# The order of weight preparation on VectorE and of the weight transfers in a two-layer mixture-of-experts kernel

## The diff under test

In the tile that is an expert's first, VectorE now multiplies `mid`, turns the next up weight, adds up the tile before, makes the low part of down, and only then takes the low part of `m`; before, `m`'s low part and the sums came first, and both next weights were turned behind the low part of down. The next gate weight is turned in the expert's second tile, after its `mid` (a third look into `switch` finds that tile; in an expert of one tile it stays in that tile). In every tile the sums now come ahead of `m`'s low part. ScalarE makes down's high part ahead of `m`'s in a first tile. On the DMA queue the store of the turned down weights goes ahead of the load of the next gate weight, and the load of the next but one up weight ahead of the load of down.

```diff
--- before.py
+++ after.py
@@ -516,6 +516,7 @@
                 link(nc.vector.tensor_tensor(same[:, 1:TILES], te[:, 1:TILES], te[:, 0:TILES - 1], ALU.is_equal))
                 link(nc.vector.scalar_tensor_tensor(same[:, 1:TILES], same[:, 1:TILES], float(OLD), te[:, 1:TILES],
                                                     ALU.mult, ALU.max))
+                link(nc.vector.memset(same[:, 0:1], 0.0))
                 link(nc.vector.tensor_copy(self.switch, same[SWITCH_AT:W, :]))
 
                 dve.wait_ge(slots_done, 1)
@@ -661,16 +662,26 @@
 
                 pairs(eng, first, last, lambda t: when(eng, used > t.n - 1, lambda: body(t)))
 
-            def by_switch(eng, t, body):
+            def by_switch(eng, t, body, third=False):
 
                 if isinstance(t.n, int) and t.n == 0:
                     e_next = switch_at(eng, 1)
                     when(eng, e_next < E, lambda: body(e_next, 0), lambda: body(None, 0))
                     return
                 e_next, e_down = switch_at(eng, t.n + 1), switch_at(eng, t.n)
+                if not third:
+                    when(eng, e_next < E,
+                         lambda: when(eng, e_down < E, lambda: body(e_next, e_down), lambda: body(e_next, None)),
+                         lambda: when(eng, e_down < E, lambda: body(None, e_down), lambda: body(None, None)))
+                    return
+                e_before = eng.value_load(self.switch[0:1, bass.ds(t.n - 1, 1)], min_val=0, max_val=OLD)
+
+                def not_down(e):
+                    when(eng, e_before < E, lambda: body(e, None, e_before), lambda: body(e, None))
+
                 when(eng, e_next < E,
-                     lambda: when(eng, e_down < E, lambda: body(e_next, e_down), lambda: body(e_next, None)),
-                     lambda: when(eng, e_down < E, lambda: body(None, e_down), lambda: body(None, None)))
+                     lambda: when(eng, e_down < E, lambda: body(e_next, e_down), lambda: not_down(e_next)),
+                     lambda: when(eng, e_down < E, lambda: body(None, e_down), lambda: not_down(None)))
 
             block = ctx.enter_context(nc.Block())
 
@@ -687,23 +698,37 @@
                     rows = self.turned_down
                     return rows[e] if isinstance(e, int) else rows[bass.ds(e, 1)].rearrange("o p w -> (o p) w")
 
-                def expert(e, e_next):
+                def expert(e, e_next, e_after):
                     if keeps:
-                        load_after(GATE, e, DOWN, e)
-                        load_after(UP, e, UP, e_next)
-                        load_after(DOWN, e, GATE, e_next)
+                        sp.wait_ge(turned_done[DOWN], e * PAIRS + PAIRS)
                         sp.dma_start(kept_rows(e), turned_gd[:]).then_inc(down_moved, 16)
+                        load_nat(sp, GATE, e_next)
+                        load_after(UP, e_next, UP, e_after)
+                        load_after(GATE, e_next, DOWN, e_next)
                     else:
-                        load_after(GATE, e, GATE, e_next)
-                        load_after(UP, e, UP, e_next)
                         sp.wait_ge(lo_done[GATE], e * PAIRS + PAIRS)
                         sp.dma_start(turned_gd[:], kept_rows(e)).then_inc(down_moved, 16)
-
-                with sp.Fori(0, E - 1) as j:
-                    expert(j, j + 1)
-                expert(E - 1, E - 1)
+                        load_after(UP, e_next, UP, e_after)
+                        load_after(GATE, e_next, GATE, e_after)
+
                 if keeps:
+                    load_after(GATE, 0, DOWN, 0)
+                    load_after(UP, 0, UP, 1)
+                else:
+                    load_after(GATE, 0, GATE, 1)
+                    load_after(UP, 0, UP, 1)
+                with sp.Fori(0, E - 2) as j:
+                    expert(j, j + 1, j + 2)
+                expert(E - 2, E - 1, E - 1)
+
+                if keeps:
+                    load_after(DOWN, E - 1, GATE, E - 1)
+                    sp.dma_start(kept_rows(E - 1), turned_gd[:]).then_inc(down_moved, 16)
                     sp.wait_ge(down_moved, E * 16)
+                else:
+                    sp.wait_ge(lo_done[GATE], E * PAIRS)
+                    sp.dma_start(turned_gd[:], kept_rows(E - 1)).then_inc(down_moved, 16)
+                sp.wait_ge(nat_in[GATE], E * 64 + 64)
 
             @block.gpsimd
             def _(pool):
@@ -850,10 +875,7 @@
 
                     first = isinstance(t.n, int) and t.n == 0
 
-                    def middle(e_up=None):
-                        if e_up is not None:
-                            act.wait_ge(gu_done, t.n + 1)
-                            hi(UP, e_up)
+                    def middle():
                         act.wait_ge(mt_done, t.n + 1)
                         nc.scalar.copy(m_hi[:].rearrange("p k t -> p (k t)"), ps_m[:]).then_inc(mhi_done, 1)
 
@@ -867,12 +889,14 @@
                         if e_down is None:
                             if e_next is not None:
                                 hi(GATE, e_next)
-                            middle(e_next)
+                                act.wait_ge(gu_done, t.n + 1)
+                                hi(UP, e_next)
+                            middle()
                         else:
-                            middle()
                             if not first:
                                 act.wait_ge(down_done, t.n)
                             hi(DOWN, e_down)
+                            middle()
                             if e_next is not None:
 
                                 hi(GATE, e_next)
@@ -957,36 +981,40 @@
                                                 ALU.subtract).then_inc(mlo_done, 1)
                         if not last:
                             turn_x(At(t.n + 2, t.half + 1, t.par))
+
+                    def body(e_next, e_down, e_before=None):
+                        if not last:
+                            x_parts(At(t.n + 1, None, 1 - t.par))
+                        if e_next is not None and e_down is None:
+                            if e_before is not None:
+                                turn(GATE, e_before + 1)
+                            lo(GATE, e_next)
+                            middle()
+                            lo(UP, e_next)
+                            accumulate(t.n - 1)
+                            middle_lo()
+                            turn(DOWN, e_next)
+                            return
+                        middle()
+                        if e_before is not None:
+                            turn(GATE, e_before + 1)
+                        if first:
+                            turn(DOWN, 0)
+                        if e_down is not None:
+                            turn(UP, e_down + 1)
                         if not first:
                             accumulate(t.n - 1)
-
-                    def body(e_next, e_down):
-                        if not last:
-                            x_parts(At(t.n + 1, None, 1 - t.par))
-                        if e_down is None:
-                            if e_next is not None:
-                                lo(GATE, e_next)
-                            middle()
-                            if e_next is not None:
-                                lo(UP, e_next)
-                            middle_lo()
-                            if e_next is not None:
-                                turn(DOWN, e_next)
-                        else:
-                            middle()
-                            middle_lo()
-                            if first:
-                                turn(DOWN, 0)
+                        if e_down is not None:
                             lo(DOWN, e_down)
+                        middle_lo()
+                        if e_next is not None:
+
                             turn(GATE, e_down + 1)
-                            turn(UP, e_down + 1)
-                            if e_next is not None:
-
-                                lo(GATE, e_next)
-                                lo(UP, e_next)
-                                turn(DOWN, e_next)
-
-                    by_switch(dve, t, body)
+                            lo(GATE, e_next)
+                            lo(UP, e_next)
+                            turn(DOWN, e_next)
+
+                    by_switch(dve, t, body, third=True)
 
                 used = used_count(dve)
                 turn(GATE, 0, True)
```

## The program it belongs to

```python
def _L0_ffn_ref(hidden_states, gate_weight, up_weight, down_weight, topk_idx, topk_weight):
    B, S, H, I, E, K = (4, 2048, 1024, 512, 32, 4)
    ...
    perm = jnp.argsort(flat_expert)
    tok_sorted = jnp.repeat(jnp.arange(n), top_k)[perm]
    ...
    xs = x[tok_sorted]
    g = jax.lax.ragged_dot(xs, jnp.swapaxes(gate_weight, 1, 2), group_sizes)
    u = jax.lax.ragged_dot(xs, jnp.swapaxes(up_weight, 1, 2), group_sizes)
    hmid = jax.nn.silu(g) * u
    o = jax.lax.ragged_dot(hmid, jnp.swapaxes(down_weight, 1, 2), group_sizes)
    o = o * flat_weight[perm][:, None]
    y = jnp.zeros((n, h), dtype=x.dtype).at[tok_sorted].add(o)
    return y.reshape(b, s, h)
x = L0_attn_x                                    # (2, 2048, 1024)
x = x + 0.5 * _L0_ffn_ref(_layernorm(x, axis=-1), ...)
x = x + _L0_attn_ref(_layernorm(x, axis=-1), ...)
x = x + 0.5 * _L0_ffn_ref(_layernorm(x, axis=-1), ...)   # same weights, same routing
```

## Baseline

| what | value |
|---|---|
| time, median of 3 runs | 7508.1 us (7495.9 to 7508.3) |
| the profiled execution's own time, and its span | 7489.2 us, 7487.5 us |
| TensorE matmul busy | 6864.5 us (92%) |
| VectorE, ScalarE, GpSimd busy | 57%, 31%, 25% |
| 300 to 2900 us (first expert layer): TensorE busy, clock, DMA share | 2358.9 of 2600 us, 0.95, 0.73 |
| 1520 to 1530 us: TensorE busy, granted clock | all, 1.00 |
| 1546 to 1551 us: TensorE busy, granted clock | 0.60 of 5 us, 0.80 |
| 1551 to 1556 us: TensorE busy, granted clock | 4.92 of 5 us, 0.52 |
| starts of the updates of `m_sums` on VectorE, from 1513 us | 1513.38, 1531.96, 1553.94, 1575.17, 1590.80 |
| of these, waited for the transfer of `m_sums` | 1531.96 (1.19 us), 1575.17 (1.61 us) |
| TensorE m_ps_o waiting for `m_sums`, whole span | 7.8 us in 2 waits |
| store of turned down weights, issue to landing | 18.3 us median (2 MB) |
| load of a natural up weight, issue to landing | 14.2 us median for 512 KB pieces |

### Its profile

The page is one execution under the profiler, slowest core; times in us unless marked ns, Lnnn a source line. Parts: engine busy times, 40 slices in busy tenths (PEclk is TensorE's granted clock), DMA queues, the critical chain, the costliest instruction groups (busy, mean ns, idle before and its releaser), DMA issues. The chain is left out here.

```text
span 7487.5 us, 109772 instructions
## 1 busy us (share of the span) xinstructions
PE 6864.5 (92%) x32880; PEld 5469.7 (73%) x32881; DVE 4244.2 (57%) x5782; ACT 2323.5 (31%) x3591; POOL 1897.6 (25%) x2164
## 2 busy tenths in 40 slices
PE   4799999999999978999997999969999999999997
PEld 2577777777777766888876777757777777777776
DVE  8565565556566646666664433435555555555554
ACT  5222222222222214555553222222223222232221
POOL 0333333333333330000000000013434334333333
PEclk9899999999999988999998999989999999999999
DMA  8777777767878752111102232256566665656663
GB/s 293 177 191 177 183 191 178 181 170 191 190 179 195 183 139 81 46 48 45 50 35 109 106 112 101 104 135 167 164 166 168 161 163 165 168 165 172 166 179 114
DMA packets 608797, 1105.34 MB, mean 148 GB/s; under 512 B 45538, under 2 KB 447458, under 8 KB 596192
## 3 DMA queue, kind: packets, MB, share of 16 engines
q1 hardware_dynamic: 462432, 663.04, 36.6%
q0 software_dynamic: 127872, 408.00, 17.6%
q10 hardware_dynamic: 18432, 33.56, 1.2%
HBM read 825.51 MB, written 306.18 MB: 151 GB/s over the span
## 5 line engine op out<-in xcount | busy, mean ns | idle before, releaser
L718 POOL DMA_INDIRECT m_xg<-normalized_rows,m_x_at x1080 | 1137.9, 1054 | 474.5 <-issue 256.4
L77 PE MATMUL m_ps_g<-m_w_hi,m_x_hi 128*128 128x512 f32 x2112 | 899.7, 426 | 94.8 <-DVE m_x_lo L935 77.3
L858 ACT CAST m_m_hi<-m_ps_m 128x512 fp32r<-128x512 f32 x266 | 155.9, 586 | 2641.5 <-PE m_ps_m L809 2641.5
L78 PE MATMUL m_ps_g<-m_w_lo,m_x_hi 128*128 128x512 f32 x2112 | 871.8, 413 | 0.0
L79 PE MATMUL m_ps_g<-m_w_hi,m_x_lo 128*128 128x512 f32 x2112 | 868.6, 411 | 0.0
L77 PE MATMUL m_ps_o<-m_w_hi,m_m_hi 128*128 128x512 f32 x2112 | 841.4, 398 | 15.7 <-DVE m_w_lo L922 7.9
L79 PE MATMUL m_ps_o<-m_w_hi,m_m_lo 128*128 128x512 f32 x2112 | 840.3, 398 | 0.0
L78 PE MATMUL m_ps_o<-m_w_lo,m_m_hi 128*128 128x512 f32 x2112 | 840.0, 398 | 0.0
L79 PE MATMUL m_ps_u<-m_w_hi,m_x_lo 128*128 128x512 f32 x2112 | 838.5, 397 | 0.0
L77 PE MATMUL m_ps_u<-m_w_hi,m_x_hi 128*128 128x512 f32 x2112 | 838.1, 397 | 0.0
L78 PE MATMUL m_ps_u<-m_w_lo,m_x_hi 128*128 128x512 f32 x2112 | 837.8, 397 | 0.0
(11 more groups left out here) (258 smaller groups left out, 12438.0 us busy)
## 6 DMA issues: line engine op xcount, KB each, us to landing
m_nat_gate_down<-n_L_ffn_gate_weight_dram SPq DMA_DIRECT2D x264, 512.0 KB
m_nat_up<-in_L_ffn_up_weight_dram SPq DMA_DIRECT2D x264, 512.0 KB, 14.2
m_nat_gate_down<-n_L_ffn_down_weight_dram SPq DMA_DIRECT2D x128, 512.0 KB, 10.6
turned_down_weights<-m_turned_gate_down SPq DMA_DIRECT2D x32, 2048.0 KB, 18.3
m_turned_gate_down<-turned_down_weights SPq DMA_DIRECT2D x32, 2048.0 KB, 8.8
attention_weights<-s_prob_t ACTq DMA_DIRECT2D x128, 256.0 KB, 2.4
v_prob_t<-attention_weights SPq DMA_DIRECT2D x32, 1024.0 KB, 5.7
m_xg<-normalized_rows,m_x_at POOLq DMA_INDIRECT x1080, 4.0
```

Of the source, the lines that this page charges most:

```text
L77: nc.tensor.matmul(out, x_hi, w_hi, start=start, stop=False)
L78: nc.tensor.matmul(out, x_hi, w_lo, start=False, stop=False)
L718: nc.gpsimd.indirect_dma_start(xg[t.par][:, b * 256:(b + 1) * 256], None, self.xn.rearrange("n (a h) -> (n a) h", a=4), bass.IndirectOffse ...
L858: nc.scalar.copy(m_hi[:].rearrange("p k t -> p (k t)"), ps_m[:]).then_inc(mhi_done, 1)
```

## Measured

Change in run time: +5.2%.

The changed kernel takes 7890.3 us (7882.5 to 7895.7, four runs) against 7505.0 us (7495.9 to 7508.3, four runs) of the kernel before: ratio 1.0515, 95% interval 1.0496 to 1.0533. It is 5% slower, where 5% faster was forecast.

A forecast was written before the change was run, and what follows sets the result against it. TensorE was taken to bound both expert layers, waiting for `mid` on VectorE. Savings of 254 and 102 us, together 356, gave 7508 - 356 = 7152 us; the prediction was 7155 us, range 7105 to 7240.

The forecast's parts named there:

- The change removes no work: Both expert layers: the gain comes only from reordering, ending the 266.1 us in 66 waits of TensorE for `mid`.
- VectorE is free again long before the next `mid`: Expert tiles: with one turn of 4.6 us behind each `mid`, VectorE finishes well ahead of the next, 17.3 us later.
- The terms of the sum: Two tiles across each expert's stretch: 31 x 8.2 = 254 us saved in the first layer, 31 x 3.3 = 102 us in the second.
- The rival: First layer's 132 tiles: the sums' 21.2 us round trip sets the pace, adding 515 us, giving 7667 us; slower had chance 0.04.
- TensorE should not wait: At `m`'s low part, now behind the sums: needed only after 48 further matmuls, about 11 us behind the transposes.
- The store's wait: First layer: VectorE's 1.7 us wait for the store of turned down weights goes, as the store gets some 17 us more.

The follow-up runs named there:

- the short form: Kernel before, order of work untouched, with VectorE's loop written with three branches instead of four (246 and 220 instructions instead of 320 and 292): 7496.3 us, ratio 1.0001.

## Afterwards

### Why the prediction was wrong

The forecast was 7155 us, down 353 us from 7508.1; the measured time is 7890.3 us. The new order of work won 289 us, and the way in which it was written down lost 686 us.

**The main cause: the changed kernel's VectorE fetches its own loop from memory again in every round.** Finding an expert's second tile was written as more copies of a tile's work in the loop, 452 and 410 instructions of 64 bytes for the two layers against 320 and 292. The queue that carries instructions moved 814 packets against 32. The loops of the two layers make 158 rounds of two tiles, and 782 / 158 makes 4.9 packets of 8.2 KB more in each. VectorE stood idle for 1359.5 us ahead of the first instruction of its tiles, with nothing to wait for, where it had been 67.3 us. With the same order of work and a loop of 302 and 272 instructions the kernel took 7204.7 us, 685.6 us less than 7890.3, and moved 32 packets. With the order of the kernel before and a loop of 436 and 396 instructions it took 8062.9 us against 7493.6, 569.3 us more, and moved 814; the price is not the same in the two orders. The Trainium skill, "Runtime: NRT & Kernel Launch", section "Instruction fetch mechanics", says that a taken branch whose target is not in the current window of two 16 KiB pages forces a fetch of the target page before execution goes on; the packets, the stall behind the branches and the vanishing of both with the shorter loop agree with it.

**Where the 686 us lie.** The profiled spans of the changed kernel with the long and the short loop differ by 7880.4 - 7205.3 = 675.1 us. TensorE's wait for `mid` differs by 333.4 us (392.5 against 59.1): a stall of VectorE, 7.7 us in the mean and 17.1 us at most, often outlasts the slack it has before the next `mid`. The ends of the two layers, where 13 of the 79 rounds of each layer find nothing to do, differ by 104.9 us and 101.9 us. TensorE's matmuls themselves took 128.5 us longer (6910.2 against 6781.7 us busy), at a mean granted clock of 0.940 against 0.975. These four make 668.7 us.

**"The change removes no work" and "VectorE is free again long before the next `mid`": the step that failed.** Both are true of the work: in a stretch of the trace VectorE had done its work about 7 us before the next `mid` was due, and then stood idle for 13.7 us. What the forecast left out is that an engine can be free and yet have no next instruction. The diff showed it, six copies in place of four in a loop written out twice, and it was read as control flow without a price. The sum had no term for it; the missing term measured 686 us.

**The terms of the sum, 8.2 us for each expert of the first layer (254 us) and 3.3 us of the second (102 us): right in kind, and low, with a loss beside them that was not in the sum.** The short loop shows them without the main cause. From an expert's first tile to its third the new order won 8.5 us in the first layer (34.7 us against 43.2) and 4.1 us in the second (35.0 against 39.1), 273 and 132 us over 32 experts. But in the first layer the third and the fourth tile, which the forecast left as they were, lost 3.8 us together, 121 us over 32 experts. What is left is 152 + 133 = 285 us in the trace, and 7493.6 - 7204.7 = 288.9 us in the times. With the order of the kernel before, the short form won nothing (7496.3 us), so all of it is the order's. That 7204.7 us lies inside the range of 7105 to 7240 us is in part luck, as the gain was larger than forecast and the loss was not foreseen. Which of the two parts of the change, the turns or the store's place, won how much was not separated.

**The rival, that the round trip of the sums through memory becomes the pace of the first layer: not in every tile, but it accounts for most of the 121 us.** It stood at 7667 us, with 3.9 us lost in each of 132 tiles. With the short loop VectorE waits 553.1 us in 68 waits for the sums in the first layer, where it had been 71.3 us in 56. Most of it stands in an expert's third tile, 410 us, and holds up all that VectorE does behind it: in the 27 experts of four tiles that have a next one, where the low part of the next gate weight stands ahead of the fourth tile's `mid`, that `mid` came late, after a wait for the sums of 11.2 to 17.1 us, and TensorE lost 57.3 us there and 9.8 us at `m`'s low part. Behind these waits, from the fourth tile to the next, the mean granted clock was 0.947 where the other tiles had 1.00; as an estimate, 5.3% of the 593 us of these tiles, 31 us, went to that. In the second layer the wait in the third tile was 200 us, and TensorE lost nothing by it. So the round trip cost up to 3.8 us once in each expert of the first layer, and not in each tile. This is read from the trace of one run; no run put the sums back behind `m`'s low part alone. With the long loop the rival's side of the forecast came true for another reason.

**"TensorE should not wait" for `m`'s low part: nearly right.** 21.3 us in 11 waits with the short loop. The sums hold back not `m`'s low part so much as the next `mid`.

**The store's wait: it went, and a larger one came.** With the short loop VectorE hardly waits for the store (3.3 us, once); it waits for the gate's natural weights, which are loaded behind the store, 71.1 us in 20 waits between 1000 and 2800 us, where it had waited 43.4 us in 22 for the store. These waits stand in an expert's second tile, where TensorE did not wait for `mid`; but they come ahead of the sums of that tile, and whether they lengthen the round trip in the third tile was not tried.

### What to carry to other kernels

In this kernel a branch written out as copies inside a device loop was not free when it was not taken. Count the instructions of the loop body, and look at the instruction queue's packets and at "issue" ahead of the first instruction behind a branch. If packets grow with the rounds, write the common pieces once and put small branches around what differs. An engine that waits longer in one tile may show it only in the next: look at what stands behind the wait in its program. To learn whether an order of work is good, run it in the shortest code that has it; here the same order was 5% slower in one writing and 4% faster in another.

### What the runs showed of the hardware

- VectorE's loops of 320 instructions (20.5 KB) and less were not fetched again in each round: 31 or 32 packets in the whole span. Loops of 396 to 452 instructions (25.3 to 28.9 KB) were, always with the same 814 packets, for two kernels of different lengths and orders. That is 40 KB a round (782 x 8.2 KB / 158), more than the loop is long; what of it came twice, or came unused, stays open. Where between 320 and 396 the border lies, and whether a loop's place in memory moves it, was not tried. The Trainium skill, "Advanced Engine Details and Errata", section "ISA Cache", gives 32KB in two lines of 16KB, 256 instructions each. By these figures, as an estimate, a loop of 28.9 KB that starts inside a line can touch three lines; that this is why it was not held is not shown by any run here.
- A round in which nothing is done costs VectorE 103 / 13 = 7.9 us more in the first layer when its loop is fetched, and 100 / 13 = 7.7 us in the second, with nothing else on the DMA engines there. Between tiles the idle time ahead of `m_x_lo` was 7.7 us in the mean (1359.5 us in 176 places) and 17.1 us at most.
- The cost is in time and not in bandwidth: 6.4 MB more beside 1105 MB; the instruction queue took 0.3% of the DMA engines' time.
- TensorE's clock fell behind a wait. With the short loop TensorE waited 2.97 us, until 1659.08 us, for a fourth tile's `mid`; the granted clock was 1.00 from 1656 to 1658 us and 0.50, the lower of its two levels (1.2 GHz), from 1660 to 1664 us.
